# A ternary feed-forward layer's last pass: int8 activations transposed by DMA and unpacked on arrival, down weights made ternary on ScalarE

### What does this kernel compute?

```
_weight_quant(w): scale = 1/clip(mean|w|, 1e-5);  wq = clip(round(w*scale), -1, 1)/scale
_act_quant(x):    scale = 127/clip(max|x| per row, 1e-5);  xq = clip(round(x*scale), -128, 127)/scale
_bitlinear(x, w) = act_quant(x) @ weight_quant(w).T
ffn(h) = bitlinear(silu(bitlinear(h, w_gate)) * bitlinear(h, w_up), w_down)
x = x + gb * ffn(h)
```

### What does the change do?

The transposes of the quantised activations leave TensorE. pqb is stored as it is, 4096 int8 values per row read as 2048 words of 16 bits, one store of 512 KB per tile (`pq_store`) into scr_q. In the down pass SP loads each tile with a transposing DMA into a buffer Qw (four buffers of 4 KB per partition), word columns on partitions (`q_load`); ScalarE unpacks half a tile per instruction, 2048 elements per partition, from Qw to Ap (`a_unpack`), for pair 0 in the last iteration of the gate and up pass, for pair 1 after the last quantisations, and for pair i + 1 behind `e1_copy(i)`. The quantisation of a tile waits for the store of the tile two before. The ternary step of the down weights becomes an activation with the function Sign on ScalarE, two behind their two rounds in each slot (`d_pair_of`), and leaves VectorE. The diff, cut to its core (declarations, and the deletions of `tr_act`, `pT_part`, `pt_store`, `d_clamp` and their calls, are left out where the text tells them):

```diff
-    scr_p = dscr("scr_p", [NT, 2, 128, 16, 128], F16)
+    scr_q = dscr("scr_q", [NT, 128, INNER // 2], U16)
-    pT = [at("pT%d" % b, 152 + 4 * b, [128, 16, 128], F16) for b in range(2)]
+    Qw = [at("Qw%d" % b, (152, 156, 132, 136)[b], [128, 16, 128], U16) for b in range(4)]
...
-            def a_load(i, x):
...
+            def pq_store(tile):
+                s.wait_ge(f_pq, 8 * (tile // 2) + PQDONE[tile % 2])
+                s.dma_start(out=scr_q[tile], in_=pqb[tile % 2][:, :].bitcast(U16)
+                            ).then_inc(pq_st[tile % 2], 16)
+
+            def q_load(tile):
+                s.wait_ge(pq_st[tile % 2], 16 * (tile // 2 + 1))
+                if tile in (2, 3):
+                    s.wait_ge(f_p, 8 * NT)
+                elif tile >= 4:
+                    s.wait_ge(a_un, 2 * (tile - 4) + 2)
+                s.dma_start_transpose(out=Qw[tile % 4][:], in_=scr_q[tile]
+                                      ).then_inc(q_in[tile % 4], 16)
...
                 if last:
-                    a_load(0, 0)
-                    a_load(0, 1)
+                    q_load(0)
+                    q_load(1)
                     d_load(0, 4 * i)
                 if i > 0:
-                    pt_store(2 * i - 2, 0)
+                    pq_store(2 * i - 2)
                 if sums:
                     prd_load(4 * m + 3)
                     prd_load(4 * m + 4)
                 if i > 0:
-                    pt_store(2 * i - 2, 1)
+                    pq_store(2 * i - 1)
...
-            for x in range(4):
-                a_load(1, x)
+            q_load(2)
+            q_load(3)
             for tile in range(NT - 2, NT):
-                pt_store(tile, 0)
-                pt_store(tile, 1)
+                pq_store(tile)
...
                 if more:
-                    a_load(i + 2, 0)
-                    a_load(i + 2, 1)
+                    q_load(2 * i + 4)
+                    q_load(2 * i + 5)
...
-                t.wait_ge(a_in[b], n)
+                t.wait_ge(a_un, 4 * i + 1)
...
+                t.wait_ge(a_un, 4 * i + 2)
                 product(X, A12, DB21, first=False)
                 if i == 0:
-                    tr_act(NT - 2, 0)
...
+                t.wait_ge(a_un, 4 * i + 4)
                 product(Z, A22, DT4)
...
             def a_sum(i, x):
                 if x == 0:
-                    v.wait_ge(a_in[i % 2], 64 * (i // 2 + 1))
+                    v.wait_ge(a_un, 4 * i + 4)
...
+            def d_sign(n):
+                m, y = n // 4, n % 4
+                a.wait_ge(d_act, n + 1)
+                if y == 0:
+                    a.wait_ge(w8_st[m % 2], NST[m % 2] + 16 * (m // 2))
+                    if m >= 2:
+                        a.wait_ge(t_sum, 64 + 4 * (m - 2) + 4)
+                a.activation(out=dq[m % 2][:, y, :], in_=prd[n % 3][:, :].bitcast(I32),
+                             func=AF.Sign, saturate=False).then_inc(d_used, 1)
+
+            def d_pair_of(n):
+                d_round(n)
+                d_round(n + 1)
+                d_sign(n)
+                d_sign(n + 1)
...
             def quant(tl, q):
                 if i > 0:
-                    a.wait_ge(f_tp, 2 * (tl - 2) + q // 2 + 1)
+                    a.wait_ge(pq_st[y], 16 * i)
...
+            def a_unpack(i, x):
+                tile = 2 * i + x // 2
+                a.wait_ge(q_in[tile % 4], 16 * (tile // 4 + 1))
+                if i == 0:
+                    a.wait_ge(f_u, 8 * NT - 12 + 4 * (x // 2))
+                elif i == 1:
+                    a.wait_ge(f_pq, 4 * NT)
+                else:
+                    a.wait_ge(s_s, 2 * NT + 4 * (i - 2) + 4)
+                    a.wait_ge(g_p, w_after(i - 2, (1, 2, 7, 4)[x]))
+                h = x % 2
+                a.activation(out=Ap[i % 2][x][:, :, :].rearrange("p (a e) t -> p a e t", e=2),
+                             in_=Qw[tile % 4][:, 8 * h:8 * h + 8, :].bitcast(I8).rearrange(
+                                 "p a (t e) -> p a e t", e=2),
+                             func=AF.Identity).then_inc(a_un, 1)
...
             for i in range(1, NT // 2):
                 e1_copy(i)
+                if i + 1 < NT // 2:
+                    for x in range(4):
+                        a_unpack(i + 1, x)
```

More of the change, by code:

```diff
@@ L14 @@
 I8 = mybir.dt.int8
+U16 = mybir.dt.uint16
 AF = mybir.ActivationFunctionType
@@ L265, in build_nc @@
     d_act = sem("d_act"); d_used = sem("d_used");
-    pt_st = [sem("pt_st%d" % b) for b in range(2)]
-    a_in = [sem("a_in%d" % b) for b in range(2)]
+    pq_st = [sem("pq_st%d" % b) for b in range(2)]
+    q_in = [sem("q_in%d" % b) for b in range(4)]
+    a_un = sem("a_un")
     w_u = sem("w_u");
@@ L740, in _ @@
                 s.dma_start(out=G7[:, j], in_=scr_g7[j]).then_inc(w_in[j], 16)
-            def pt_store(tile, half):
-                s.wait_ge(f_pT, 4 * tile + 2 * half + 2)
-                s.dma_start(out=scr_p[tile, half], in_=pT[half][:]).then_inc(pt_st[half], 16)
             def prd_load(n):
@@ L1278, in _ @@
                         tr_p(c + 1, u)
[L1280 to L1297, removed]
             def g_product(bank, lhs, j, x, first=True):
@@ L2450, in quant @@
                              scale=pfac[y][:]).then_inc(f_pq, 1)
[L2452 to L2455, removed]
-                else:
-                    a.wait_ge(pj_out, 4 * NP)
-                bank = P[7] if tl < NT - 2 else LASTB[2 * (tl % 2) + half]
-                unpack(pT[half][:, 8 * h:8 * h + 8, :], bank, 256 * h).then_inc(f_pT, 1)
+            def a_unpack(i, x):
[5 more added lines that the diff above has]
+                    a.wait_ge(f_pq, 4 * NT)
+                else:
+                    a.wait_ge(s_s, 2 * NT + 4 * (i - 2) + 4)
[5 more added lines that the diff above has]
+                             func=AF.Identity).then_inc(a_un, 1)
             def e1_copy(i):
@@ L2481, in _ @@
                     x_copy(k)
-                    if i > 0:
-                        if j == 0:
-                            quant(ta - 2, 2)
-                        else:
-                            pT_part(*((ta - 2, 0), (ta - 2, 1), (tb - 2, 1))[j - 1], 0)
-                    w_copy(k)
-                    if i > 0:
-                        if j == 0:
-                            quant(ta - 2, 1)
-                        else:
-                            pT_part(*((ta - 2, 0), (ta - 2, 1), (tb - 2, 1))[j - 1], 1)
+                    if i > 0 and j == 0:
+                        quant(ta - 2, 2)
+                    w_copy(k)
+                    if i > 0 and j == 0:
+                        quant(ta - 2, 1)
                     silu11(k)
@@ L2526, in _ @@
                         if sums:
-                            d_round(n + 4)
-                            d_round(n + 5)
+                            d_pair_of(n + 4)
+                        if not more:
+                            a_unpack(0, 2)
+                            a_unpack(0, 3)
                         quant(ta, 0)
@@ L2534, in _ @@
                 quant(NT - 2 + y, q)
-            for tl in range(NT - 2, NT):
-                for half in range(2):
-                    pT_part(tl, half, 0)
-                    pT_part(tl, half, 1)
+            for x in range(4):
+                a_unpack(1, x)
             for i in range(1, NT // 2):
                 e1_copy(i)
+                if i + 1 < NT // 2:
+                    for x in range(4):
+                        a_unpack(i + 1, x)
     ctx.close()
```

75 lines of the change are left out of this document (7 added, 68 removed).

### Where does the old version spend its time?

The page is one execution under the profiler, slowest core; times in us unless marked ns, Lnnn a source line. Parts: engine busy times, 40 slices in busy tenths (PEclk is TensorE's granted clock), DMA queues, the critical chain, the costliest instruction groups (busy, mean ns, idle before and its releaser), DMA issues.

```text
span 2927.5 us, 54665 instructions; the slowest of 8 cores (2910.9 to 2927.5 us)
## 1 busy us (share of the span) xinstructions
PE 2799.1 (96%) x17120; PEld 1591.8 (54%) x17234; DVE 2015.8 (69%) x3399; ACT 1329.6 (45%) x2285; POOL 514.9 (18%) x548
## 2 busy tenths in 40 slices
PE   5899999889999999999999999999999999999999
PEld 2566666556666766676676444444444444444444
DVE  2588888865566656576664688888877777655555
ACT  1556666454333332333233377777776666500000
POOL 1111111110000000000001235554553433100000
PEclk7799999999999999999999999999999999999999
DMA  9778887587756665565666323333321121755553
GB/s 220 142 171 182 182 181 178 135 160 195 248 184 195 207 190 173 164 182 161 180 200 211 130 85 100 122 103 115 101 98 48 53 79 67 236 180 173 173 173 115
DMA packets 364771, 453.12 MB, mean 155 GB/s; under 512 B 187588, under 2 KB 232772, under 8 KB 362696
## 3 DMA queue, kind: packets, MB, share of 16 engines
q1 hardware_dynamic: 354504, 424.46, 48.1%
q0 software_dynamic: 9984, 25.17, 6.1%
HBM read 337.33 MB, written 124.80 MB: 158 GB/s over the span
## 4 chain that ended last, share of the span: by engine, by line
PE 68%; DMA 11%; DVE 9%; issue 5%; ACT 3%; SPq 2%; DVEq 0%; POOL 0%; ACTq 0%; POOLq 0%
PE P L1359 13%; PE P L1371 13%; PE P L1301 10%; PE P L1126 8%; PE P L1225 7%; PE P L1156 6%; PE P L1108 3%; DMA prep<-dT 3%; PE P L1167 2%; DVE psums L1798 2%; DMA prep<-uT 2%; DMA prep<-gT 2%; PE P L1068 2%; DMA x2r<-scr_x 1%; PE P L1204 1%
## 5 line engine op out<-in xcount | busy, mean ns | idle before, releaser
L1225 PE MATMUL P<-PJ,hid 128*128 128x512 bf16 x2000 | 444.7, 379 | 4.0 <-ACT hid L2359 1.5
L2359 ACT ACTIVATE hid<-P,fcb_s 128x256 bf16<-128x256 f32 x512 | 214.7, 470 | 440.8 <-PE P L1126 440.8
L1371 PE MATMUL P<-D,Ap 128*128 128x512 fp8e4 x1792 | 388.8, 380 | 0.1
L1225 PEld LDWEIGHTS P<-PJ,hid 128*128 128x128 bf16 x2048 | 199.1, 98 | 234.6 <-issue 3.8
L1371 PEld LDWEIGHTS P<-D,Ap 128*128 128x128 f16 x1792 | 175.5, 98 | 212.0 <-issue 2.2
L872 POOL TENSOR_TENSOR va<-mv,epsc 128x1 f32<-128x1 f32 x96 | 29.4, 306 | 1361.5 <-DVE mv L1510 866.0
L1301 PE MATMUL P<-G,S 128*128 128x512 fp8e4 x1024 | 241.8, 379 | 22.2 <-DVE gE L1997 12.5
L1359 PE MATMUL P<-Uw,XA 128*128 128x512 fp8e4 x1024 | 233.9, 379 | 0.0
L1126 PE MATMUL P<-xn2T,FCa 128*128 128x256 bf16 x2048 | 227.2, 273 | 6.8 <-DVE x2r L1832 6.3
L1359 PE MATMUL P<-Uw,XB 128*128 128x512 fp8e4 x1024 | 231.5, 379 | 0.0
L1126 PE MATMUL P<-xn2T,FCb 128*128 128x256 bf16 x2048 | 226.8, 273 | 0.0
(11 more groups left out here) (173 smaller groups left out, 4697.8 us busy)
## 6 DMA issues: line engine op xcount, KB each, us to landing
prep<-gT SPq DMA_DIRECT2D x128, 256.0 KB, 3.5
prep<-uT SPq DMA_DIRECT2D x128, 256.0 KB, 3.2
x1r<-scr_x SPq DMA_DIRECT2D x64, 512.0 KB, 5.2
scr_p<-pT SPq DMA_DIRECT2D x64, 512.0 KB, 3.2
Ap<-scr_p SPq DMA_DIRECT2D x64, 512.0 KB, 4.9
xr<-x SPq DMA_DIRECT2D x32, 512.0 KB, 5.1
scr_x<-hb SPq DMA_DIRECT2D x32, 512.0 KB, 3.7
x2r<-scr_x SPq DMA_DIRECT2D x32, 512.0 KB, 6.4
```

The costliest lines, as they stand in the source:

```text
L1225: mm = t.matmul(out=bank[:], lhsT=hid[:, (kc + 16) % 32, 128 * j:128 * (j + 1)], rhs=PJ[:, kc, 512 * n:512 * (n + 1)], start=(kc == first) ...
L1371: mm = t.matmul(out=bank[:], lhsT=lhs[:, m, :], rhs=rhs[:, m, :], start=(first and m == 0), stop=(m == 15), skip_group_check=not first)
L2359: a.activation(out=hid[:, (oc + 16) % 32, :], in_=bank[:, CX * b:CX * b + CX], func=AF.Gelu, bias=fcb[:, oc:oc + 1]).then_inc(gelu_out, 1)
```

### How long did it take before?

| | us |
|---|---|
| median of 3 runs | 2925.08 |
| lowest and highest of the 3 | 2920.11, 3327.26 |
| profiled execution: span of the slowest core | 2927.5 |
| spans of the eight cores | 2910.9 to 2927.5 |

### What was predicted before the run?

The prediction took TensorE's own time as the bound nearly everywhere. Gains of 26.6 + 1.8 + 10 + 5 = 43.4 us off the 2927.5 us span gave 2884.1, less 2.4 for the median: 2882 us, range 2866 to 2902.

### Did it help?

New time over old: 0.9833, so faster.

The changed kernel takes 2875.18 us (median of 5 runs, beside 2925.08 of the kernel before); the ratio is 0.9833, 95% interval 0.9813 to 0.9852. Forecast were 2882 us and a range of 2866 to 2902.

A forecast was written before the change was run, and what follows sets the result against it.

The forecast's parts named there:

- Transposes: Activation transposes leaving TensorE: all their time comes back, 26.6 us in the gate and up pass, 1.8 in the down pass.
- Clamp and sign: First regime, 8 iterations: without the clamp TensorE's 1.74 us wait for gE goes, 13.9 us less 4 charged, so 10.
- the charge of 0.5 us in 8 iterations: Third group, first regime: signs ahead of xh_tile make the first p_block end at 9.9 us, wanted at 9.5; 4 us charged.
- Waits for S and gH stay: Gate and up pass: TensorE's waits for x_sum (S) and h_sum (gH) are not moved by the change; nothing gained.
- Change of passes: First pair of the down pass: TensorE's 4.45 us pause and 1 us of lower clock go; 5 us taken, bounds 0 to 5.4.
- The new wait that I feared: Down pass, pair 1: S2 ready only about 2 us before TensorE wants it; if late, a wait as long as the old.
- Unpacks: Down pass, ScalarE: 64 unpacks of 2048 elements at 2.0 us each (1 to 4), four per pair, hidden.
- Transposing load: Down pass: each tile's transposing load takes 5 us, within 8.8 us of room per tile, so hidden.
- A: Down pass, pairs 2 to 15: the transposing load becomes the bound, 3600 us at 34.5 us per tile; chance 0.09.
- B: First regime: ScalarE's slots, each 1.25 us longer, become the bound, so the kernel ends at 2896 us; chance 0.17.
- C: First regime: the wait for S goes too, 10.6 us more, and all 13.9 of the clamp's; 2867 us; chance 0.09.
- D: TensorE is not the bound where thought: another engine takes up all of the 26.6 us, leaving 2909; chance 0.03.

The follow-up runs named there:

- e3: The changed kernel with 60 groups of eight dummy identity transposes put back on TensorE in the gate and up pass; ratio 0.9913 to the kernel before.
- e2: The kernel before with only the sign moved to ScalarE, transposes, unpacks and loads as before; ratio 0.9944 to the kernel before.
- e10: The kernel before with one pair of clamps placed behind the second block product instead of the third; ratio 0.9956 to the kernel before.
- e5: The changed kernel with each sign done twice on ScalarE, first into a buffer that nobody reads; 2882.88 us (one run).
- e8: The changed kernel with GpSimd's two groups of dt sums moved away from x_sum; ratio 0.9813 to the kernel before.
- e9: The changed kernel with e8's edit and VectorE's y_stats of the second tile placed behind h_sum; 2855.81 us, ratio 0.9753 to the kernel before.
- e6: The changed kernel with one further transposing load of each tile from 4 on, into buffers that nobody reads; 2872.41 us (one run).
- e7: The changed kernel with two further transposing loads of each tile from 4 on, into buffers that nobody reads; 2923.6 us (one run).
- e4: The changed kernel with q_load as a plain DMA of the same bytes, so the tiles arrive untransposed; ratio 0.982 to the kernel before.
- e1: The changed kernel with the ternary step back as VectorE's clamp in its old places and no sign on ScalarE; ratio 0.9914 to the kernel before.

### Why the forecast came out as it did

- *Transposes* (26.6 + 1.8): 26.3 in the gate and up pass by e3. The step held.
- *Clamp and sign* (13.9 less 4, so 10): this is the term that was mis-sized. The gain was 14.6 (e2), and 13.8 with the clamp merely moved (e10). The step that failed is the charge of 0.5 us in 8 iterations for the late first block: no such wait came, and an iteration takes 54.45 us, below the 54.6 to 55.2 forecast. The rest of the difference is small waits that the sum left out. One of 0.18 us in the first group of each of 8 iterations, where h_sum stood behind another pair of clamps, went with the sign (e2) and stays in e10; that is 1.5 us more. In the second regime three of 0.35 to 0.41 came with the sign and one of 0.40 went, which takes 0.8 off; why stays open. In the third group of after, counted from its first product at 1917.48, y_mod ends 5.06 us in (forecast 5.3), c21_sum 7.7 (8.1), and the block product 9.1 (9.9), against 9.5 wanted:

```profile
1920.19 2.35 POOL L949 TENSOR_TENSOR x1r<-x1r,sbt 128x1024 f32<-128x1024 f32 x1
...
1924.48 0.68 DVE L1965 TENSOR_TENSOR gE<-P,gH 128x512 f32<-128x512 f32 x1
...
1925.90 0.69 DVE L1977 TENSOR_TENSOR pbuf<-gS,P 128x512 f32<-128x512 f32 x1
```

  Two signs take 1.13 us, not the 1.25 charged, and the five small operations overlap to 0.7. Four tenths of a microsecond decided, and the chain of five steps was priced too dear in all. e5 shows that it was near: 1.13 us more on ScalarE brings the wait.
- *Waits for S and gH stay*: right in the first regime, 7 times 1.35 and 0.53 listed; the small ones that came in the second regime are waits for S and gH too and were not forecast. That they need not stay is e8 and e9.
- *Change of passes* (5): 8.4 - 1.8 = 6.6 us on core 0, more on others (core 3 paused for 5.9 us listed). The 6.6 are the pause of 4.4, two waits of 0.3 that I left out, and the clock. I took 1 us for the clock where it was 1.6: behind the pause eight transposes start 0.107 us apart instead of 0.056, and the next six matmuls 0.426 instead of 0.216, which is the lower of the two levels. The granted clock was read over 55 us, of which these 2.5 us are a small part; in 2551 to 2555 us alone it is 0.60:

```profile
2545.00:2551.00 6.00, 1.72 (x17) 1.03 (x15) 4.34 (x6) 1.94 (x2) 0.00 (x0) 0.98 0.64 256
2551.00:2555.00 4.00, 4.00 (x18) 1.90 (x17) 3.12 (x3) 1.94 (x2) 0.00 (x0) 0.60 0.40 158
2555.00:2560.00 5.00, 5.00 (x24) 2.25 (x23) 2.13 (x3) 0.00 (x0) 0.00 (x0) 1.00 0.90 279
```

  The new wait that I feared had 3.3 us to spare, not 2: the sum S2 of pair 1 is ready at 2504.2, wanted at 2507.5.
- *Unpacks* (2.0 us each, hidden): 1.90 us, hidden. *Transposing load* (5 us, hidden): lands in 5.5, hidden, with room for a second one (e6) and not for a third (e7). A plain load lands in 6.5 us (e4) and takes 1.6 us of all 16 engines (39.2% of 16 x 200 us moved 26.22 MB, so 25 us of engine time for 512 KB), half of the 3.2 of the transposing one. So the Trainium skill's rule that a transposing DMA is as fast as an ordinary one (Advanced Engine Details and Errata, X-Bar Transpose) held here for the landing and not for the engine time. The estimate of 21 us from the Trainium skill's 1309 ns per block (VectorE: DVE Perf Modes, The three transpose paths) is refuted for a whole tile in one DMA: the sixteen blocks do not go in turn at that price.
- *Rivals*: A and B did not happen, but each has its place, which e7 and e5 reach. C was refuted as a by-product of the change and came true as an edit of its own. D is refuted by e3: TensorE's own time came back whole.

In sum 43.4 us were forecast and 49.9 measured: 4.6 more from the sign, 1.6 more in the down pass, 0.3 less from the transposes, 0.2 unnamed; the rest is rounding and the scatter of the medians.

### What carries over to other kernels?

Where one engine is busy throughout, read its timeline in starts, lay them beside the steady time per instruction, and take the length of an iteration; here every transpose moved off it came back whole, and the busy share didn't show it. A short instruction that is sometimes six times as long is worth more than its sum: here moving one pair of clamps by one block gave what moving all of them to another engine gave. Before a chain of half a dozen steps is charged with tenths of a microsecond, keep both answers; and when TensorE's own work shrinks, price again each short pause that stays: in e1 the same collision became longer, and the clock was sometimes lower behind it.

### What did the runs show of the hardware?

- VectorE's clamp (int32 to fp8) takes 0.42 us alone and up to 2.57 when it starts while a GpSimd tensor_tensor runs; x_sum's f16 operations 0.43 alone and 1.18 so. A clamp stays at 0.42 when such an operation is listed as starting 0.1 us after it. VectorE's f32 operations on 512 columns (0.69 us) showed no such stretch beside the same GpSimd work.
- One transposing load of 512 KB moves as some 2000 packets of 256 bytes, takes 2.9 to 3.2 us of 16 engines, holds SP for 1.6 to 5.4 us (median 3.1; plain loads 0.33) and lands in 5.5.
- ScalarE's Sign of 512 int32 to fp8 takes 0.61 us, its unpack of 2048 int8 from SBUF with a stride of two bytes 1.90 us, the old unpack of 1024 from PSUM 1.015: twice the elements cost less than twice the time.
- After a pause of 4.45 us (before, change of passes) TensorE was granted 0.60 of its higher clock over 2551 to 2555 us, and 0.57 behind some of the pauses of 2.2 us in e1. No matmul of the gate and up pass before ran slower behind the pauses of 1.7 us there.
